# A fused token, scan and attention kernel: the result stored from its own tile in rows of 960 B, and more products on zeros in TensorE's pauses

## The diff under test

The result gets a tile of its own, `fin`, of 240 numbers a row (an image has 2 x 114 = 228 of them in each partition), and the last 12 are set to zero by GpSimd at the start. The output in memory is (image, partition, 256), of which 240 are written and 228 read back. Image 0 is still stored from ScalarE's queue and image 1 from SyncE's, now in one transfer that waits for both of VectorE's copies. Products on zeros are added at five places of the prologue, at block 8 (six small ones, ahead of the wait for the variances), after the loop's last sum, and two in the scores.

```diff
+ROW, PITCH = 240, 256
-END_FILL = (1, 1)
-LOOP_FILL = {11: 6, 12: 0}
+END_FILL = (1, 2, 1, 1)
+PRO_FILL = (2, 2, 1, 2, 2)
+LOOP_FILL = {8: 6, 11: 6}
...
+        fin = sb("fin", [CP, B, ROW])
-        cenO, scaled, fin, rstdS, q0 = cenA, tap, hT, spe[:, 0, :], spr[0:HD, 0, :]
+        cenO, scaled, rstdS, q0 = cenA, tap, spe[:, 0, :], spr[0:HD, 0, :]
...
-            for m in range(CK):
-                sp.wait_ge(s["fin1"], m + 1)
-                sp.dma_start(out[:, m, T:2 * T], fin[:, m, T:2 * T]).then_inc(s["outd"], 16)
-            sp.wait_ge(s["outd"], 16 * (1 + CK))
+            sp.wait_ge(s["tail"], 1)
+            sp.wait_ge(s["fin1"], CK)
+            sp.dma_start(out[1, :, 0:ROW], fin[:, 1, :]).then_inc(s["outd"], 16)
+            sp.wait_ge(s["outd"], 16 * B)
...
+            gp.memset(fin[:, :, CK * T:ROW], 0.0).then_inc(s["tail"], 1)
             gp.wait_ge(s["ones"], 3)
+            gp.wait_ge(s["tail"], 1)
...
-            ac.activation(fin[:, :, 0:T], bank(MIX[0][0][0], CP, CK * T).rearrange("p (m t) -> p m t", t=T), ACT.Copy)\
-              .then_inc(s["fin0"], 1)
+            ac.activation(fin[:, 0, 0:CK * T], bank(MIX[0][0][0], CP, CK * T), ACT.Copy).then_inc(s["fin0"], 1)
             ac.wait_ge(s["fin0"], 1)
-            ac.dma_start(out[:, :, 0:T], fin[:, :, 0:T]).then_inc(s["outd"], 16)
+            ac.wait_ge(s["tail"], 1)
+            ac.dma_start(out[0, :, 0:ROW], fin[:, 0, :]).then_inc(s["outd"], 16)
...
-                ve.tensor_copy(fin[:, m, T:2 * T], mixed(1, m)).then_inc(s["fin1"], 1)
+                ve.tensor_copy(fin[:, 1, m * T:(m + 1) * T], mixed(1, m)).then_inc(s["fin1"], 1)
...
+                    if d == 0 and n == DK - 1:
+                        keep_warm(PRO_FILL[2], Y[1])
...
             last.then_inc(s["patch"], 1)
+            keep_warm(PRO_FILL[0], 0)
...
             conv(0, CONV_PE, 3, 0, 0).then_inc(s["conv2"], 1)
+            keep_warm(PRO_FILL[1], Y[1])
             pe.wait_ge(s["ld_128"], 16)
             x_proj(0, 3)
+            keep_warm(PRO_FILL[3], Y[1])
...
             conv(1, 0, PREP, 0, 4).then_inc(s["cv1"], 1)
+            keep_warm(PRO_FILL[4], Y[1])
...
-                    stay_warm(LOOP_FILL.get(m, 0))
+                    if m != PE_AT["var"]:
+                        stay_warm(LOOP_FILL.get(m, 0))
...
                 if m == PE_AT["var"]:
+                    stay_warm(LOOP_FILL[m])
                     pe.wait_ge(s["s1"], DK + 1)
                     token_variance()
...
                     last.then_inc(s["ysum_last"], 1)
+            keep_warm(END_FILL[3], VALUES[1])
...
                 scores(1, b, qk01[HD:128, 0, :], qk01[HD:128, 1, :]).then_inc(s["sc1"], 1)
+            keep_warm(END_FILL[2], VALUES[1])
...
-    out = nc.dram_tensor("out_0", (CP, CK, NT), _mybir.dt.float32, kind="ExternalOutput").ap()
+    out = nc.dram_tensor("out_0", (B, CP, PITCH), _mybir.dt.float32, kind="ExternalOutput").ap()
```

More of the change, by code:

```diff
@@ L247, in fusion_block @@
                  "c_out c_in0 c_in1 c_in2 c_in3 negA0 negA bt bT0 bT1 D0 D1 turn dT0 dT1 dT2 dTd dx skip "
-                 "attz dtp xabs xexp xlog w s1 s2 dtv dtuv bu bu_half dA hs hc hc_last ysum ysum_last yturn yg0 yg1 ygT back0 back1 zp zs "
+                 "attz dtp xabs xexp xlog w s1 s2 dtv dtuv bu bu_half dA hs hc hc_last ysum ysum_last yturn tail yg0 yg1 ygT back0 back1 zp zs "
                  "opc cenO sqO varO rstdO xnO qke g1e glp gm1 gm2 gex wmean woutc small vp q0 sc mx "
@@ L1287 @@
     r = _run(nc, per_core, core_ids=list(range(CORES)))
-    got = np.stack([np.asarray(r.results[c]["out_0"]).reshape(CP, CK, B, T) for c in range(CORES)])
-    return np.ascontiguousarray(got.transpose(0, 3, 4, 2, 1).reshape(CORES * B, T, C))
+    got = np.stack([np.asarray(r.results[c]["out_0"])[:, :, 0:CK * T].reshape(B, CP, CK, T) for c in range(CORES)])
+    return np.ascontiguousarray(got.transpose(0, 1, 4, 3, 2).reshape(CORES * B, T, C))
```

## What the kernel has to compute

```python
h = concat([tok(x) + pos_emb, txt], axis=1)            # (16, 114, 192): 37 image tokens, 77 text tokens
# a bidirectional selective scan, 384 channels, 16 states
xz = layernorm(h) @ in_proj.T                          # xin and gate z
for direction in (forward, backward):
    xc = silu(causal_depthwise_conv(xin, width 4))
    dt_r, Bm, Cm = split(xc @ x_proj.T);  dt = softplus(dt_r @ dt_proj.T + bias)
    h_t = h_{t-1} * exp(dt_t * A) + dt_t * Bm_t * xc_t;  y_t = sum_n h_t * Cm_t + xc_t * D
    out += y * silu(z)
h = h + out @ out_proj.T
# attention of three experts (64 wide), each token keeping two of them by a gate
n = layernorm(h); gate = top-2 softmax(relu(n @ Wg1) @ Wg2)
for e in range(3): ys[e] = masked_softmax(q_e @ k_e.T / 8) @ v_e      # q_0 goes through a 3-tap convolution
h = h + (ys * gate) @ Wp + bp                          # (16, 114, 192)
```

## Where the time went without the edit

| | |
|---|---|
| median of three runs | 113.92 us |
| profiled execution: its time, its span on the slowest core (core 1) | 112.71 us, 110.9 us |
| spans of the eight cores | 107.5 to 110.9 us |
| busy on core 1: TensorE, VectorE, ScalarE, GpSimd | 84%, 71%, 66%, 59% |
| granted clock over 50 to 56 us | cores 1, 2, 3, 7: 0.50; cores 0, 4, 5, 6: 1.00 |
| granted clock over 16 to 24 us | cores 4, 5, 6: 0.83, 0.84, 0.83; the others 1.00 |
| granted clock over 95 to 110.9 us | core 0: 0.95; core 1: 1.00 |
| TensorE's pauses in the prologue on core 1, between 9 and 24 us | 0.55, 0.58, 0.63, 0.57, 0.95 us |
| one large product on zeros; two in a row, on core 1 in the tail | 0.38 us; 0.60 us |
| last product's copy ends; end of the span | 106.59 us; 110.9 us |

### One profiled run, no edit

The page is one execution under the profiler, slowest core; times in us unless marked ns, Lnnn a source line. Parts: engine busy times, 40 slices in busy tenths (PEclk is TensorE's granted clock), DMA queues, the critical chain, the costliest instruction groups (busy, mean ns, idle before and its releaser), DMA issues. The chain is left out here.

```text
span 110.9 us, 2297 instructions; the slowest of 8 cores (107.5 to 110.9 us)
## 1 busy us (share of the span) xinstructions
PE 93.2 (84%) x848; PEld 65.9 (59%) x848; DVE 78.7 (71%) x136; ACT 73.5 (66%) x182; POOL 64.9 (59%) x62
## 2 busy tenths in 40 slices
PE   5988977867998799889999988878977799999930
PEld 2366762734466567573766677755754597676720
DVE  0002188799999949899497999999999831689310
ACT  4000477779599999999487999999950015937410
POOL 8400863310599999977726999999999600400000
PEclk9999999999999999995589999999999999999999
DMA  3989580108670000496000000000000000000020
GB/s 76 229 214 262 103 185 29 31 0 138 232 310 0 0 6 5 122 318 231 8 3 0 0 6 0 0 0 6 0 0 6 0 0 0 6 0 0 0 65 4
DMA packets 3628, 7.19 MB, mean 65 GB/s; under 512 B 1552, under 2 KB 2483, under 8 KB 3360
## 3 DMA queue, kind: packets, MB, share of 16 engines
q1 hardware_dynamic: 3408, 6.95, 23.7%
q10 hardware_dynamic: 208, 0.09, 0.3%
HBM read 6.83 MB, written 0.20 MB: 63 GB/s over the span
## 5 line engine op out<-in xcount | busy, mean ns | idle before, releaser
L674 DVE TENSOR_TENSOR_SCAN hs<-dA,ps 128x456 f32<-128x456 f32 x48 | 49.0, 1084 | 4.0 <-PE ps L835 2.2
L353 POOL TENSOR_TENSOR hc<-hs,cbc 128x912 f32<-128x912 f32 (+1 forms) x26 | 46.2, 1798 | 5.6 <-PE ps L835 2.6
L406 ACT ACTIVATE dA<-dt,negA 128x226 f32<-128x226 f32 x96 | 37.4, 476 | 0.5 <-DVE dt L657 0.5
L835 PE MATMUL ps<-D,early 57*128 57x228 f32 x192 | 31.6, 407 | 3.8 <-DVE hs L674 2.5
L835 PEld LDWEIGHTS ps<-c,hc 64*114 64x114 f32 (+1 forms) x360 | 18.0, 137 | 10.5 <-POOL hc L353 6.8
L835 PE MATMUL ps<-c,hc 64*114 64x64 f32 (+1 forms) x360 | 21.8, 231 | 2.8 <-POOL hc L353 2.3
L835 PEld LDWEIGHTS ps<-D,early 57*128 57x128 f32 x192 | 15.2, 193 | 8.5 <-DVE hs L674 5.2
L339 POOL TENSOR_TENSOR D<-eye,bT 128x456 f32<-128x456 f32 x8 | 7.7, 961 | 7.8 <-DVE dtu L661 6.2
L835 PE MATMUL ps<-warm 128*128 128x512 bf16 (+1 forms) x26 | 7.8, 434 | 1.3 <-POOL warm L293 1.3
L314 POOL TENSOR_TENSOR D<-c 128x512 f32<-128x512 f32 x3 | 3.1, 1039 | 7.3 <-DMA c<-in_c 7.3
L433 ACT ACTIVATE sq<-cenA 96x228 f32<-96x228 f32 x2 | 0.8, 394 | 9.5 <-DVE cenA L599 9.5
(11 more groups left out here) (167 smaller groups left out, 135.8 us busy)
## 6 DMA issues: line engine op xcount, KB each, us to landing
cbc<-c_rows SPq DMA_DIRECT2D x2, 1368.0 KB, 9.8
cbc<-c_rows SPq DMA_DIRECT2D x2, 456.0 KB, 6.0
early<-in_wtok SPq DMA_DIRECT2D x2, 288.0 KB, 4.7
win<-in_win SPq DMA_DIRECT2D x2, 288.0 KB, 7.6
wqk<-in_wqk SPq DMA_DIRECT2D x1, 312.0 KB
wout<-in_wout SPq DMA_DIRECT2D x1, 288.0 KB, 7.6
c<-in_c SPq DMA_DIRECT2D x1, 262.0 KB, 7.3
early<-in_pat SPq DMA_DIRECT2D x1, 216.0 KB, 3.3
```

What stands on the lines that cost most here:

```text
L353: gp.tensor_tensor(o.rearrange("p (b n t) -> p b n t", b=n, t=T), x.rearrange("p (b n t) -> p b n t", b=n, t=T), c, ALU.mult).then_inc(s[" ...
L406: ac.activation(dst[:, n, :, lo:hi], bt(dt[:, d, i, :])[:, :, lo:hi], ACT.Exp, scale=negA[:, d, i, q * STATES + n:q * STATES + n + 1]).the ...
L674: ve.tensor_tensor_scan(o, a, b_, 0.0, op0=ALU.mult, op1=ALU.add).then_inc(s["hs"], 1)
L835: return pe.matmul(o, w, x, start=start, stop=stop, **kw)
```

## Measured

The edit saved 3.7% of the run time.

The kernel takes 109.77 us (median of 4 runs, 109.64 to 109.86), against 114.05 us for the kernel before in the same comparison (113.69 to 114.5). The ratio is 0.963, with a 95% interval of 0.958 to 0.968.

A forecast was written before the change was run, and what follows sets the result against it. The prediction took TensorE's clock to set which core ends last. It summed 113.92 - 1.8 (clock) - 0.4 (store) + 0.15 (added products) = 111.9 us and predicted 111.8 us, range 110.2 to 113.9 us.

The forecast's parts named there:

- What bounds the kernel: Whole kernel: TensorE's clock, more than any engine's work, sets which core ends last; 107.5 us on core 0, 110.9 on core 1.
- Count half: Clock falls on the eight cores: some survive or move, so 1.8 us is saved of a possible 3.4 us.
- The rule that a fall moves on: Any of eight cores: some clock fall survives or moves elsewhere, since falls depend on timing; only 1.8 us saved.
- The two kinds of fall: TensorE's clock: to 0.50 from about 49 to past 56 us, or 0.83 mean over 16 to 24 us; both must go.
- The bound itself: Slowest core's end if every clock fall vanished: core 0's 107.5 us, 3.4 us less.
- The store, 0.4 us: Final store: one transfer of 960 B rows behind one wait omits an issue and half the descriptors, saving 0.4 us.
- the landing of 3.1 us: Final store before the change: the last two transfers, of 456 B rows, landed 3.1 us after issue.
- The added products, 0.1 to 0.2 us: Products on zeros: about free in block 8's and the prologue's pauses; two in the scores may add 0.1 to 0.2 us.
- The other side: Loop's later blocks or tail: fills push clock falls there and added products sit on the path, giving 114.3 us; slower by over 1%: 0.07.

## Review

### Why the prediction was wrong: the direction and the mechanism of the clock held, the count of falls and the store did not

The forecast was 111.8 us, in a range of 110.2 to 113.9 us; the kernel takes 109.77 us against 114.05 us before. The main cause is twofold, and each half is about as large as the other. TensorE's clock no longer falls to half on any of eight cores: with the new products and the old store the kernel took 112.08 us, 2.25 us less than the kernel before beside it. And the store completes earlier: from there to the full change it is another 2.3 us, about 2.0 us of it in the store and 0.3 us in the loop. The term of the sum that failed most is the store, put at 0.4 us.

- **What bounds the kernel** was said rightly. TensorE's clock set which core ended last: spans of 107.5 us at full clock in the loop and 110.9 us with a fall to 0.50 from 50 to 56 us. With the six small products of block 8 alone taken out of the new kernel, the fall was back on five cores (0.50 from 50 to 56 us on core 0) and the time was 112.64 us instead of 109.77 us. Each fall there cost 1.7 to 1.9 us.
- **"Count half" of the 3.4 us** was the step that failed for the clock. I expected a fall to survive or move on some core, as falls depend on timing. None did: means of 0.999 and 1.000 on all cores in the profile, and no lower than 0.998 in the other three runs. The rule that a fall moves on was the prediction's own, and no row supported it. The 2.25 us are what is left after the new products' own cost, some 0.7 us, so what they removed was worth about 3 us, nearly all of the 3.4 us.
- **The two kinds of fall are not worth the same,** which the prediction did not say. Without the nine products of the prologue one of eight cores had a mean of 0.83 over 16 to 24 us in the profile. But such a fall lengthens the work up to block 8 by 0.4 to 0.7 us (by 1.7 us on one core where it lasted longer), and the nine products lengthen it by 0.4 us, so they mostly gain little. That kernel still took 111.21 us in the median (109.65 us in the profiled execution), for a reason that is not shown.
- **The bound itself was partly luck.** Core 0's 107.5 us before were copies that ended at 104.82 us and 2.7 us of store, the shortest of the eight. The kernel after ends at 107.8 us by another sum: copies that end up to 0.8 us later, and 2.2 us of store. (The 0.95 that the table of before gives for core 0 over 95 to 110.9 us comes from the time behind its own end; over 95 to 107.5 us it was at 1.00.)
- **The store, 0.4 us, was the largest error.** It is 2.0 us on the slowest core. I counted one issue less and fewer descriptors, and took the landing of 3.1 us as given. The trace of before held the hint: SyncE waited 1.9 to 3.5 us for one and the same transfer on the eight cores, and on seven of them the wait went on for 0.8 to 2.2 us after the last packet. With the images apart in memory at a pitch of 512 B, but rows of 456 B, the kernel took 110.74 us in two transfers and 110.52 us in three, so the number of transfers is worth nothing that shows. With the old tile and layout, in which image 0's row of 456 B is followed at once by image 1's, it took 112.08 us with three transfers and 111.83 us with one late one. Each pair timed together differs by 1.3 us. Of these, 0.3 us lie in the loop, where one VectorE product takes 0.85 us instead of 0.54 us with the old store, and about 1.0 us comes with the images apart. Rows of 960 B instead of 456 B are worth the remaining 0.8 to 1.0 us, and of that about half is the padding: rows of 912 B back to back took 110.24 us.
- **Whether it is two queues that write next to each other,** or that rows start and end at odd places, in the old layout was not tried apart, and nor was the old tile apart from the old layout. The Trainium skill, in DMA: Bandwidth & Descriptors, section Specifications, says that below 512 B a write becomes a read-modify-write. By that rule the 456 B rows are the costly ones, and the trace agrees for 456 B against 960 B (waits of 1.5 to 1.9 us against 1.3 to 1.4 us), but rows of 912 B, above that size, also waited 1.5 to 2.3 us. The Trainium skill, in the same page's section Anatomy of one DMA — SWDGE (gpsimd) path, puts most of a transfer's fixed time into the confirmation of the last write; it says so of transfers issued by GpSimd, and these are issued by SyncE and ScalarE. The trace agrees in the old layout, where the wait went on for 1.0 to 2.5 us after the last recorded packet, and not in the new one, where it was 0.3 to 0.4 us of 1.7 us from issue to landing.
- **The added products, 0.1 to 0.2 us,** were undersized: 0.4 us in the prologue and 0.3 us in the scores. I had seen that the prologue's pauses were as long as the products, but the ones inside and right behind the projection of the step sizes still put off the next product by 0.39 us. From the output projection to the last copy it is 17.65 us with the two products in the scores and 17.34 us without, on every core.
- **An effect that the prediction did not have:** a packet of instructions that meets the store. Without the tail's three products the kernel is at full clock and computes faster, and yet took 110.76 us, as on four of eight cores a packet of 16 KB ran beside the store, and SyncE waited 2.7 to 3.0 us instead of 1.4 us. The same was so on the slowest core of the kernel before, the 110.9 us from which the prediction counted: a packet at 107.2 us, and rows until 110.0 us. So a part of its 3.4 us over core 0 was neither the clock nor the layout. In the new kernel the packet comes some 7 us before the store on every core, and in the one with the new products and the old store too, so a part of the 2.25 us may be the packet moved away.
- **The other side,** 114.3 us with falls pushed into later blocks, did not come: all eight cores are at 1.00 from 60 to 107 us.

The measured saving (4.3 us) is larger than that of the profiled spans (3.1 us) because the profiled execution of before, 112.71 us, was faster than its timed ones (113.69 us and up). What made those slower no trace shows.

### What to carry to other kernels

When all cores must finish, look at the granted clock of every core and every stretch, give each fall its own filler just ahead of it, and test each by leaving it out alone: a six-product filler of half a microsecond was worth 2.9 us here. Price the fillers too: nine large ones cost 0.4 us and spared falls that mostly cost 0.4 to 0.7 us. For a final store compare the waits of the cores with the time in which packets are recorded; if the wait outlasts them, change where the rows lie in memory (apart, padded, one row per partition) before counting transfers. When a small edit to an engine's stream costs or saves more than its instructions can, see whether a packet of the instruction queue has come to lie beside the last transfer.

### What the runs showed of the hardware that I had not expected

- The clock fell behind pauses of only 0.3 to 0.4 us: TensorE was busy for 5.33 of 6.00 us from 44 to 50 us on core 0 of the kernel without block 8's six, and stood at 0.50 for the next 6 us while it was busy all the time. Cores of one execution differ with the same instructions: five fell, three did not, with a pause of 0.34 to 0.39 us on each.
- Two stores of 85.5 KB each, in rows of 456 B that alternate in memory between two queues, were confirmed 1.0 to 2.5 us after their last packet; with the images apart and rows of 960 B it was 0.3 to 0.4 us.
- On the cores where a 16 KB packet of instructions ran beside a 90 KB store, it landed after 3.1 to 3.4 us instead of 1.7 us. Where that packet lies moved by 4 us or more when three products on zeros were left out.
- With one instruction and one wait less in GpSimd's stream, a VectorE product in the loop took 0.85 us instead of 0.54 us on eight of eight cores, behind a start of GpSimd that was 0.3 us later.
